# The subtractions of gated values in W_down's stage: all on VectorE, the old residual alone on GpSimd

## What was changed

VectorE makes the low parts of both halves of the activation, in the order in which ScalarE delivers the high parts, each behind a wait of its own. GpSimd makes none; it issues the eight sums of the old residual one behind the other, the first four at once after its copies for the adapter, the other four as their buffers come free. The pieces of the rotation move one step earlier (one of them two steps), and so does ScalarE's pair of sines. What is computed stays the same.

```diff
             @block.gpsimd
-                def lo_of_act(s):
-                    pool.wait_ge(act_hi, 2 * s + 1)
-                    nc.gpsimd.tensor_tensor(acl[:, s % NS, 1, :], act[:, s % FC, half(1)],
-                                            ach[:, s % NS, 1, :].bitcast(F32), ALU.subtract).then_inc(act_lo1, 1)
...
-                for s in range(2):
-                    lo_of_act(s)
                 for i in range(KD):
                     nc.gpsimd.tensor_copy(...).then_inc(bd_ready, 1)
...
-                for s in range(2, NSTEP):
-                    lo_of_act(s)
-                    if s in (5, 6, 7, 8):
-                        old_x(s - 5)
-                    if s in (16, 17, 18, 19):
-                        old_x(s - 12)
+                for n in range(NY):
+                    old_x(n)
             @block.scalar
-                    if s == 13:
+                    if s == 12:
                         a.wait_ge(rope, ROPE_REDUCED)
             @block.vector
                 def lo_of(s):
-                    dve.wait_ge(act_hi, 2 * s + 2)
-                    nc.vector.tensor_tensor(acl[:, s % NS, 0, :], act[:, s % FC, half(0)],
-                                            ach[:, s % NS, 0, :].bitcast(F32), ALU.subtract).then_inc(act_lo0, 1)
+                    for k, h in enumerate((1, 0)):
+                        dve.wait_ge(act_hi, 2 * s + k + 1)
+                        nc.vector.tensor_tensor(acl[:, s % NS, h, :], act[:, s % FC, half(h)],
+                                                ach[:, s % NS, h, :].bitcast(F32), ALU.subtract).then_inc(act_lo, 1)
                     dve.wait_ge(wd_hi, s + 1)
...
-                    if s == 2:
+                    if s == 1:
                         positions()
-                    if 3 <= s <= 6:
-                        angles(2 * s - 6)
-                        angles(2 * s - 5)
-                    if s == 7:
+                    if 2 <= s <= 5:
+                        angles(2 * s - 4)
+                        angles(2 * s - 3)
+                    if s == 6:
                         whole_turns()
-                    if s in (8, 9, 11):
-                        less_turns(two_pi_parts()[min(s - 8, 2)])
-                    if s == 12:
+                    if s in (7, 8, 9):
+                        less_turns(two_pi_parts()[s - 7])
+                    if s == 11:
                         size_of_angles()
-                    if s == 15:
+                    if s == 14:
                         sines()
-                    if 16 <= s <= 19:
-                        tables((s - 16) // 2, s % 2 == 0)
+                    if 15 <= s <= 18:
+                        tables((s - 15) // 2, s % 2 == 1)
             @block.tensor
                 def ready(s):
                     pe.wait_ge(wd_lo, s + 1)
-                    pe.wait_ge(act_lo0, s + 1)
-                    pe.wait_ge(act_lo1, s + 1)
+                    pe.wait_ge(act_lo, 2 * s + 2)
```

More of the change, by code:

```diff
@@ L536, in ffn_down @@
         wd_turned, wd_hi, wd_lo = sem("wd_turned"), sem("wd_hi"), sem("wd_lo")
-        act_hi, act_lo0, act_lo1 = sem("act_hi"), sem("act_lo0"), sem("act_lo1")
+        act_hi, act_lo = sem("act_hi"), sem("act_lo")
         bd_turned, bd_done, step_done = sem("bd_turned"), sem("bd_done"), sem("step_done")
```

## The computation

```python
# layer 0 (x: 32 x 32 x 512, F = 1376, rank 16, scale 0.5)
gate = lora_add(x @ W_gate.T, x, A_gate, B_gate)
up   = lora_add(x @ W_up.T,   x, A_up,   B_up)
act  = silu(gate) * up                       # 1024 tokens x 1376
x    = x + lora_add(act @ W_down.T, act, A_down, B_down)
# layer 1 needs tables of cos and sin of pos * inv_freq, times q_norm_w and k_norm_w
pos  = cache_seqlens[:, None] + arange(32)
x    = x + attention(x, Wq, Wk, Wv, Wo, k_cache, v_cache, block_table, pos)
```

## Where the time went without the edit

| | |
|---|---|
| Median of three executions | 1551.06 us (1549.23 to 1551.36) |
| The profiled execution: time, span | 1548.58 us, 1546.8 us |
| Busy over the span: TensorE, VectorE, ScalarE, GpSimd | 95%, 60%, 48%, 34% |
| `ffn_down`: first transpose of W_down, last product begins | 270.0 us, 360.3 us |
| Chain that ended last: TensorE's share of the span | 12% |

### One profiled run, no edit

One profiled execution on the slowest core, in us unless ns is written; L12 is line 12 of the kernel. 1 busy time (PEld: TensorE's weight loads), 2 busy tenths in 40 slices (PEclk: granted clock), 3 DMA queues, 4 the chain that ended last, 5 costly groups with the idle time before them and its releaser, 6 DMA issues. The chain is left out here.

```text
span 1546.8 us, 27763 instructions
## 1 busy us (share of the span) xinstructions
PE 1471.8 (95%) x8976; PEld 1297.8 (84%) x8976; DVE 925.9 (60%) x2380; ACT 749.0 (48%) x1915; POOL 530.6 (34%) x926
## 2 busy tenths in 40 slices
PE   3599999988999999998999999999999999999999
PEld 3488887766888888886999999999999999978887
DVE  2222222684666666753878888888888888733333
ACT  2121211542444446852666666666666666633332
POOL 4500000651333333313555555555555555100000
PEclk7799999998999999998999999999999999999999
DMA  8500103003665665575555555555555556583431
GB/s 218 134 27 31 37 14 101 32 28 110 187 187 169 189 189 176 173 246 203 177 191 192 191 192 191 191 192 191 192 188 193 189 186 207 187 282 113 136 109 55
DMA packets 170554, 239.57 MB, mean 155 GB/s; under 512 B 19293, under 2 KB 112637, under 8 KB 169278
## 3 DMA queue, kind: packets, MB, share of 16 engines
q1 hardware_dynamic: 148900, 165.31, 34.0%
q0 software_dynamic: 19648, 72.03, 13.8%
q10 hardware_dynamic: 1882, 0.67, 0.3%
HBM read 179.24 MB, written 58.72 MB: 154 GB/s over the span
## 5 line engine op out<-in xcount | busy, mean ns | idle before, releaser
L1469 ACT ACTIVATE pr<-pr,nmax 128x544 f32<-128x544 f32 x256 | 191.7, 749 | 210.3 <-DVE nmax L1526 210.3
L1576 PE MATMUL pS<-kg,qb 128*128 128x288 f32 (+1 forms) x1024 | 281.8, 398 | 7.5 <-PEq L924 4.6
L1599 PEld LDWEIGHTS pO<-pT,vg 128*128 128x128 f32 x2048 | 268.6, 192 | 13.3 <-ACT pT L1478 0.3
L1599 PE MATMUL pO<-pT,vg 128*128 128x128 f32 x2048 | 269.9, 275 | 0.2 <-ACT oo L1486 0.2
L1526 DVE CUSTOM_DVE_ANT_0 pr<-pS,mask,rstd_b 128x544 f32<-128x544 f32 x256 | 200.6, 784 | 75.0 <-PE pS L1576 71.1
L1295 POOL COPY kg<-kc 128x256 f32 x512 | 189.4, 421 | 120.6 <-PE pS L1576 86.9
L1576 PEld LDWEIGHTS pS<-kg,qb 128*128 128x128 f32 x1024 | 176.5, 193 | 37.9 <-issue 5.6
L1205 POOL TENSOR_TENSOR rr<-kg 128x512 f32<-128x512 f32 x80 | 103.3, 1292 | 198.6 <-DVE kg L1161 198.6
L1585 PE MATMUL pP<-ident,pr 128*128 128x128 f32 x1024 | 160.8, 280 | 0.0
L1277 PE MATMUL pp<-wTh_q,xh 128*128 (+1 forms) x384 | 158.2, 412 | 1.4 <-DVE wTl_q L1103 1.4
L1279 PE MATMUL pp<-wTh_q,xl 128*128 (+1 forms) x384 | 150.9, 393 | 0.0
(11 more groups left out here) (200 smaller groups left out, 2787.4 us busy)
## 6 DMA issues: line engine op xcount, KB each, us to landing
q_s<-qvo SPq DMA_DIRECT2D x64, 256.0 KB, 2.3
qb<-q_s SPq DMA_DIRECT2D x64, 256.0 KB, 4.3
o_s<-oo SPq DMA_DIRECT2D x32, 512.0 KB, 5.3
vn<-v_s SPq DMA_DIRECT2D x192, 64.0 KB, 2.8
on<-in_L_cond_Wo_dram SPq DMA_DIRECT2D x16, 512.0 KB, 4.7
wo_s<-wo SPq DMA_DIRECT2D x16, 512.0 KB, 3.6
kn<-in_L_cond_k_cache_dram SPq DMA_DIRECT2D x16, 512.0 KB, 4.5
v_s<-qvo SPq DMA_DIRECT2D x16, 512.0 KB, 3.1
```

What stands on the lines that cost most here:

```text
L1469: nc.scalar.activation(pr[:, k % 4, 0:NKEY], pr[:, k % 4, 0:NKEY], ACT.Exp, bias=nmax[:, i:i + 1], scale=-1.0, accum_out=total[:, i:i + 1] ...
L1576: mm = nc.tensor.matmul(pS_keys[:, keys], qb[h // HH][:, h % HH, :], kg[m % 2][:, first_page:end_page, h, :], start=True, stop=True)
L1599: nc.tensor.matmul(out, vg[m % 2][:, c, HD * h:HD * (h + 1)], pT[:, i, P * c:P * (c + 1)], start=(c == 0), stop=False)
```

## A guess before measuring

The prediction took TensorE to bound W_down's stage, losing time to VectorE's late subtractions. Its terms, 5.2 + 1.4 + 0.6 + 0.6 - 0.4, gave about 7.4 us, taken as 7: 1544 us, 1541 to 1549 in 8 cases of 10.

## Measured

The kernel needs nearly the same time, 0.49% less.

The changed kernel takes 1542.56 us, median of four (1539.69 to 1544.60), beside 1550.14 us before (1548.02 to 1551.36): a ratio of 0.9951, 95% interval 0.9931 to 0.9971, which is 4 to 11 us less. The profiled execution took 1542.48 us with a span of 1540.2 us, 6.6 us under the span before. W_down's stage, from its first transpose of W_down to the first transpose of the next stage, went from 93.96 us (270.02 to 363.98) to 88.63 us (269.70 to 358.33): 5.3 of the 6.6 us lie in the stage. It began 0.3 us earlier, and what follows it took 0.95 us less; whether the change caused these two is not known.

A forecast was written before the change was run, and what follows sets the result against it.

The forecast's parts named there:

- the five terms: W_down's stage: late waits 5.2 us, clock 1.4, first wait 0.6, earlier start 0.6, seam minus 0.4; about 7.4 us.
- later stages: After W_down's stage: may give a little back, so 7 us was taken instead of about 7.4.
- The main cause: VectorE in W_down's stage: its subtraction takes 1324 ns beside GpSimd's, 685 ns once GpSimd is done.
- VectorE's total for the subtractions: W_down's stage: hardly changes, since two subtractions at 685 ns cost 1370 ns, as much as the one did.
- The three late pauses of TensorE: W_down's stage: TensorE's waits of 0.94, 1.79 and 2.48 us for VectorE's low parts should go, 5.2 us.
- The drop of the clock: Joined last step of W_down's stage: its slower start after the longest wait should go, 1.4 us.
- The 0.72: After the longest wait in W_down's stage: the granted clock falls to 0.72 for one stretch.
- The pause before the first pass's joined step: W_down's stage: TensorE's wait of 1.13 us should shrink by about 0.6 us.
- The stage was to start 0.6 us earlier: Start of W_down's stage: comes about 0.6 us earlier, as the first subtraction starts when the first high part is there.
- The pause at the seam: Between the two passes: the wait of 0.76 us stays or grows by about 0.4, as GpSimd's last four sums fall there.
- its way to a slower kernel: GpSimd's seam sums hold both VectorE subtractions at 1324 ns, tables keep VectorE late; ends near 1556 us; slower has chance 0.05.

## Afterwards

### Why the prediction was right in sum, and where its steps missed

The forecast was 1544 us, 1541 to 1549; measured were 1542.56 us, from 1550.14. The direction and the cause held, but of the five terms three were off by half or more, one of them in sign: the forecast found 7.4 us in W_down's stage, and the profile shows 5.3 us there. It took a little off for later stages, which in the profile took 0.95 us less than before. That the whole time still fell by 7.6 us rests in part on changes outside the stage that no run ties to the change, and on the scatter of the executions; that it came so close to the 7 us forecast is in part luck.

**The main cause held.** The kernel became faster because VectorE no longer waits for GpSimd's subtractions. Before, VectorE's work with its inputs in SBUF (the on-chip memory of the operands; TensorE's results go to PSUM) waited for the instruction that GpSimd was running to end: a subtraction of 128x512 took 1324 ns, and 685 ns when GpSimd was idle. Taken off GpSimd, two cost little more than one had, 1534 ns against 1324 in a step, and the rotation's operations fell too (the angles, 128x64, in the mean from 646 to 250 ns; the taking away of whole turns, 128x512, from 930 to 681). With the subtractions moved alone and the rotation left in its old steps the kernel took 1542.77 us and the late pauses of TensorE were gone; with the rotation moved alone it took 1550.97 us and they stayed. With GpSimd given subtractions that nobody read it took 1563.02 us.

**VectorE's total for the subtractions was hardly to change.** Over the stage it rose from 28.7 to 34.0 us: 35 of the 44 subtractions took 0.68 to 0.69 us, as forecast, and the other nine, which met what GpSimd still had to do at the stage's start and at the seam between the two passes, took 0.76 to 1.79.

**The three late pauses of TensorE, 0.94, 1.79 and 2.48 us before its last steps, 5.2 us in sum, were to go.** 4.55 us went. The 0.66 us that stayed is in the main a delay carried over from the seam: in the steps with the tables VectorE needs 2.99 us for a step, and TensorE's steps, where nothing holds them, follow each other in 2.98 to 3.02, so VectorE could not make the delay good. VectorE's timeline of the changed kernel shows the step without a gap, from 337.96 to the next begin at 340.95:

```profile
337.96 1.29 DVE L660 TENSOR_TENSOR acl<-kc,ach 128x512 fp32r<-128x512 f32 x2
339.18 0.42 DVE L663 TENSOR_TENSOR wdl<-tp_d,wdh 128x256 fp32r<-128x256 f32 x1
339.51 0.68 DVE L715 TENSOR_TENSOR kc<-qb,wqk 128x512 f32<-128x512 f32 x1
340.23 0.69 DVE L715 TENSOR_TENSOR kc<-kg,wneg 128x512 f32<-128x512 f32 x1
340.95 1.29 DVE L660 TENSOR_TENSOR acl<-kc,ach 128x512 fp32r<-128x512 f32 x2
```

With GpSimd's last sums held back, the pause before this last step fell to 0.22 us.

**The drop of the clock, 1.4 us, was to go.** It went, and was worth 1.64 us: the joined last step, from its first product to the start of its last, took 10.47 us with a granted clock of 0.50 at its begin, and takes 8.83 us at 1.00. The 0.72 on which the forecast went was the mean of a longer stretch.

**The pause before the first pass's joined step was to shrink by 0.6 us.** It shrank by 0.30, from 1.13 to 0.83 us. With the subtractions moved alone it shrank by 0.65, to 0.48, so the other half goes with the rotation's move: in the changed kernel VectorE begins the subtractions of the step at 303.51, 1.10 us after ScalarE began its two high parts (302.41), and with the rotation in its old steps 0.74 us after (300.91 to 301.65). What holds VectorE there is open.

**The stage was to start 0.6 us earlier.** This step failed: from the stage's first transpose to its first product it is 3.09 us, before 2.90. The forecast left out that GpSimd, rid of its first subtractions, begins its four copies for the adapter at once, and that these too hold VectorE. The changed kernel's timeline:

```profile
269.67 3.20 POOL L600 COPY bg<-bg 128x512 f32<-128x512 f32 x4 [37.22 <-POOLq L160]
270.35 2.05 DVE L660 TENSOR_TENSOR acl<-kc,ach 128x512 fp32r<-128x512 f32 x2 [0.98 <-ACT ach L615]
```

The pair of subtractions takes 2.05 us beside the copies, and 1.29 us elsewhere.

**The pause at the seam was to grow by 0.4 us at most.** This step was mis-sized: it grew from 0.76 to 2.19 us. The forecast saw that GpSimd's last four sums fall there, but its sum did not count that each of a pair of subtractions can be held by another of them; it named this only as its way to a slower kernel:

```profile
314.68 3.30 POOL L596 TENSOR_TENSOR kg<-xh,xl 128x512 f32<-128x512 f32 x2 [34.90 <-DMA x_s<-kg]
315.75 2.77 DVE L660 TENSOR_TENSOR acl<-kc,ach 128x512 fp32r<-128x512 f32 x2 [0.64 <-ACT ach L615]
```

GpSimd's two sums and VectorE's two subtractions take turns: 2.77 us for the pair instead of 1.29. With these sums held back both pauses at the seam vanished, and the stage took 85.32 us instead of 88.63. So that way to a slower kernel did occur, and cost about 1.4 us in pauses there; its second half, that the rotation's tables would keep VectorE late to the end, came to 0.66 us.

The stage's 5.3 us are then: 3.42 us less in pauses, 1.64 for the clock, 0.19 lost at the start, and some 0.5 us that the forecast had no term for. A pause costs more than its row says: from the joined step of the first pass to that of the second, less the pauses in between, TensorE's work took 38.23 us with four pauses (the kernel before), 37.58 with three (the changed kernel) and 36.87 with one (GpSimd's last sums held back). A row counts the pause from the end of the matmul before, and matmuls that are not held overlap: one lasts 0.39 us, and the next starts 0.23 us after it.

### What to carry to other kernels

An elementwise operation given to GpSimd is not free where VectorE has work on SBUF at the same time: count the time for which it holds VectorE, and look whether the sum is shorter with both on VectorE. Where VectorE feeds the engine that sets the time, put what stays on GpSimd into stretches where VectorE is idle or works from PSUM; work that is made free to start early will start early, and may meet the next bottleneck. A mean of a group that is twice the same shape's elsewhere is worth a look at the timeline: here it was waiting, not slow work.

### What the runs showed of the hardware

VectorE and GpSimd take whole instructions in turn where both read SBUF. In the kernel before, 19 of VectorE's 22 subtractions in the stage began while an operation of GpSimd ran, and each ended 0.55 us after that one's end, however long the wait (283.64 to 284.19 us in one of them); alone one takes 685 ns. GpSimd's grew as well: its subtraction took 1265 ns at the least, 1468 in the mean. The Trainium skill, SBUF — State Buffer, section "SBUF: two separate sides", says that the two engines share a pair of ports by an exclusive lock for the whole instruction, which concerns VectorE where it has two inputs in SBUF, against an operation of GpSimd that reads SBUF, or runs in a two-port mode. The trace agrees for two inputs in SBUF: 685 to 1324 ns. An operation with one tensor and a scalar column went from 250 to 646 ns; whether it ran in a two-port mode no run shows. Those with one of their two tensors in PSUM were not held: the weight's subtraction took 407 to 417 ns beside subtractions of GpSimd that nobody read, and, with GpSimd's last sums held back, an output sum took 692 ns while one of these sums ran.

TensorE's granted clock fell to 0.50, 1.2 GHz, in the kernel before, behind pauses of 0.94, 1.79 and 2.48 us in successive steps, for three microseconds; in the changed kernel it stayed at 1.00 behind pauses of 0.66 to 1.34 us. With the subtractions moved alone it fell to 0.50 at the seam, behind pauses of 0.84 and 2.41 us.
